# Two transformer blocks on one core: feed-forward weights split early in each attention, inner bias in the activation, modulation in two instructions

## The diff under test

The loads of the feed-forward weights move from the last iterations of an attention to iterations 0 to 5, and the splits from iterations 64 to 69 to iterations 3 to 10. The first loop iteration moves from 8 to 12, so that these iterations stand outside the loop. The bias of the inner product leaves the rest matmul and its two extra rows, and is given to the GELU instruction as a bias per partition. In the attention projections the rest matmul and the products with the low activations come last, and the wait for the low parts stands behind the first four matmuls; the inner product of the feed-forward is reordered likewise. Scale and shift of a tile, six instructions before, become a multiply and an add over the whole tile.

```diff
-def three(pe, dst, cols, acts, weights, rest_rows):
+def three(pe, dst, cols, acts, weights, rest_rows, low_done, low):
...
-    pe.matmul(dst, a_rest[0:rest_rows, :], w_rest[0:rest_rows, cols], start=True, stop=False)
     for c in range(2):
-        pe.matmul(dst, a_hi[:, c, :], w_hi[:, c, cols], start=False, stop=False)
+        pe.matmul(dst, a_hi[:, c, :], w_hi[:, c, cols], start=(c == 0), stop=False)
         pe.matmul(dst, a_hi[:, c, :], w_lo[:, c, cols], start=False, stop=False)
-        last = pe.matmul(dst, a_lo[:, c, :], w_hi[:, c, cols], start=False, stop=(c == 1))
-    return last
+    pe.wait_ge(low_done, low)
+    for c in range(2):
+        pe.matmul(dst, a_lo[:, c, :], w_hi[:, c, cols], start=False, stop=False)
+    return pe.matmul(dst, a_rest[0:rest_rows, :], w_rest[0:rest_rows, cols], start=False, stop=True)
...
-def modulate(dve, dst, src, scale, shift, t):
-
-    for c in range(3):
-        n = P if c < 2 else REST
-        for b in range(SEQS):
-            cols, seq = slice(b * L, (b + 1) * L), ds(SEQS * t + b, 1)
-            last = dve.tensor_scalar(dst[0:n, c, cols], src[0:n, c * P + b * L:c * P + (b + 1) * L],
-                                     scale[0:n, c, seq], shift[0:n, c, seq], ALU.mult, ALU.add)
-    return last
+def modulate(dve, dst, src, scale, shift, t, half, done):
...
+    dve.tensor_tensor(dst, src, rows(scale), ALU.mult).then_inc(half, 1)
+    dve.wait_ge(half, t + 1)
+    dve.tensor_tensor(dst, dst, rows(shift), ALU.add).then_inc(done, 1)
...
-        FIRST, LAST, EXTRA = 8, T - TURN, 8
-        LOADS, SPLITS = LAST, T
+        FIRST, LAST, EXTRA = 12, T - TURN, 8
...
-                    if i == LOADS:
+                    if i == 0:
                         sp.dma_start(raw_rest, w1[2 * P:C, :]).then_inc(rest_in, 16)
...
+                    if i in (1, 2):
+                        sp.dma_start(mw["raw"][:, i - 1, :], w1[(i - 1) * P:i * P, :]).then_inc(w1_in[i - 1], 16)
+                    if i in (3, 4, 5):
+                        sp.dma_start(mw["raw2"][:, PARTS[i - 3], :], w2[:, PARTS[i - 3], :]).then_inc(w2_in[i - 3], 16)
...
-                    if i == SPLITS + 1:
+                    if i == 4:
                         dve.wait_ge(rest_hi, 1)
-                        dve.tensor_tensor(mw["rest"][2 * REST:BIAS, :], raw_rest, mw["rest"][0:REST, :], ALU.subtract)
-                        dve.wait_ge(bias_hi, 1)
-                        low_bias(dve, mw["rest"][BIAS:BIAS + 2, :], raw_bias, res["hot"][BIAS:BIAS + 2, PICK:PICK + 1]).then_inc(rest_lo, 1)
-                    if i in (SPLITS + 2, SPLITS + 3):
-                        c = i - SPLITS - 2
+                        dve.tensor_tensor(mw["rest"][2 * REST:BIAS, :], raw_rest, mw["rest"][0:REST, :], ALU.subtract).then_inc(rest_lo, 1)
+                    if i in (6, 7):
+                        c = i - 6
                         dve.wait_ge(w1_hi_done, c + 1)
...
-                    if i in (SPLITS + 3, SPLITS + 4, SPLITS + 5):
-                        c = i - SPLITS - 3
+                    if i in (8, 9, 10):
+                        c = i - 8
                         dve.wait_ge(w2_hi_done, c + 1)
...
-                    if i == SPLITS:
-                        act.wait_ge(rest_in, 32)
+                    if i == 3:
+                        act.wait_ge(rest_in, 16)
                         act.activation(mw["rest"][0:REST, :], raw_rest, ACT.Copy).then_inc(rest_hi, 1)
-                        act.activation(mw["rest"][REST:2 * REST, :], raw_rest, ACT.Copy)
-                        act.activation(mw["rest"][BIAS:BIAS + 2, :], raw_bias, ACT.Copy).then_inc(bias_hi, 1)
-                    if i in (SPLITS + 1, SPLITS + 2):
-                        c = i - SPLITS - 1
+                    if i == 4:
+                        act.activation(mw["rest"][REST:2 * REST, :], raw_rest, ACT.Copy).then_inc(rest_hi, 1)
+                    if i in (5, 6):
+                        c = i - 5
                         act.wait_ge(w1_in[c], 16)
-                        act.wait_ge(rest_lo, 1)
...
-                    if i in (SPLITS + 2, SPLITS + 3, SPLITS + 4):
-                        c = i - SPLITS - 2
+                    if i in (7, 8, 9):
+                        c = i - 7
                         act.wait_ge(w2_in[c], 16)
+                        if c:
+                            act.wait_ge(rest_hi, 2)
+                            act.wait_ge(rest_lo, 1)
...
             @block.scalar
             def _(act):
-                for u in range(2):
-                    for j in range(GROUP):
-                        last = act.activation(x_rest[u][BIAS:BIAS + 2, j * P:(j + 1) * P], res["ident"][BIAS:BIAS + 2, :], ACT.Copy, bias=1.0, scale=0.0)
-                    last.then_inc(s["init"], 1)
...
-                            act.activation(hid[:, m % 3, :], hp[m % 3][:, :], ACT.Gelu_apprx_tanh).then_inc(s["gelu"], 1)
+                            act.activation(hid[:, m % 3, :], hp[m % 3][:, :], ACT.Gelu_apprx_tanh, bias=res["b1"][:, l, m:m + 1]).then_inc(s["gelu"], 1)
...
-                    dst, rest = hp[m % 3][:, :], BIAS + 2
-                    pe.matmul(dst, w1_rest[0:rest, cols], x_rest[u][0:rest, :], start=True, stop=False)
+                    dst = hp[m % 3][:, :]
                     for c in range(2):
-                        pe.matmul(dst, w1_hi[:, c, cols], x_hi[u][:, c, :], start=False, stop=False)
+                        pe.matmul(dst, w1_hi[:, c, cols], x_hi[u][:, c, :], start=(c == 0), stop=False)
+                        pe.matmul(dst, w1_lo[:, c, cols], x_hi[u][:, c, :], start=False, stop=False)
+                    if m == 0:
+                        pe.wait_ge(s["xlo"], 2 * GROUP * (g + 1))
+                    for c in range(2):
                         pe.matmul(dst, w1_hi[:, c, cols], x_lo[u][:, c, :], start=False, stop=False)
-                        last = pe.matmul(dst, w1_lo[:, c, cols], x_hi[u][:, c, :], start=False, stop=(c == 1))
+                    last = pe.matmul(dst, w1_rest[0:BIAS, cols], x_rest[u][0:BIAS, :], start=False, stop=True)
```

More of the change, by code:

```diff
@@ L150, in normalise, with per_sequence, rows @@
     return act.activation(xn[:, :].unsqueeze(1), res["x"][:, ds(t, 1), :], ACT.Identity, bias=res["nb"][:, ds(t, 1)], scale=res["rs"][:, ds(t, 1)])
-def modulate(dve, dst, src, scale, shift, t):
-    for c in range(3):
-        n = P if c < 2 else REST
-        for b in range(SEQS):
-            cols, seq = slice(b * L, (b + 1) * L), ds(SEQS * t + b, 1)
-            last = dve.tensor_scalar(dst[0:n, c, cols], src[0:n, c * P + b * L:c * P + (b + 1) * L],
-                                     scale[0:n, c, seq], shift[0:n, c, seq], ALU.mult, ALU.add)
-    return last
+def modulate(dve, dst, src, scale, shift, t, half, done):
+    def per_sequence(a):
+        return a.rearrange("p c (b q) -> p c b q", b=SEQS)
+    def rows(a):
+        return a[:, :, ds(SEQS * t, SEQS)].unsqueeze(3).broadcast_to([P, 3, SEQS, L])
+    dst, src = per_sequence(dst[:, :, :]), per_sequence(src[:, 0:3 * P].rearrange("p (c n) -> p c n", c=3))
+    if shift is None:
+        dve.tensor_tensor(dst, src, rows(scale), ALU.mult).then_inc(done, 1)
+        return
+    dve.tensor_tensor(dst, src, rows(scale), ALU.mult).then_inc(half, 1)
+    dve.wait_ge(half, t + 1)
+    dve.tensor_tensor(dst, dst, rows(shift), ALU.add).then_inc(done, 1)
 def statistics(dve, res, s, bn, mv, idle, column, t):
@@ L225, in _ @@
         sp.dma_start(res["hot"][BIAS:BIAS + 2 * SEQS, :], w["hot"]).then_inc(oh_in, 16)
+        for l in range(2):
+            sp.dma_start(res["b1"][:, l, :], w[f"fc1_b{l}"]).then_inc(oh_in, 16)
     @block.scalar
@@ L255, in _ @@
         pe.wait_ge(condT_done, 2)
-        pe.wait_ge(ones_done, 2)
+        pe.wait_ge(ones_done, 8)
         for l in range(2):
@@ L282, in _ @@
         dve.memset(condT[REST:REST + 1, 2, :], 1.0).then_inc(ones_done, 1)
-        dve.memset(res[f"adapt0{SCALE_MSA}"][:, 2, :], 0.0).then_inc(ones_done, 1)
         dve.wait_ge(exp_done, 1)
@@ L307, in _ @@
     def _(pool):
+        for l in range(2):
+            for part in (SCALE_MSA, SHIFT_MSA, SCALE_MLP, SHIFT_MLP):
+                if (l, part) != (0, SHIFT_MSA):
+                    pool.memset(res[f"adapt{l}{part}"][:, 2, :], 0.0).then_inc(ones_done, 1)
         pool.memset(res["mhalf"][:, :], -0.5).then_inc(rs_done, 1)
@@ L315, in _ @@
             pool.tensor_tensor(res["nb"][:, tiles], res["nm"][:, tiles], res["rs"][:, tiles], ALU.mult).then_inc(rs_done, 1)
-    return {"feat_read": (feat_read, 2), "hot": (oh_in, 16), "gates": (gate_out, 64)}
+    return {"feat_read": (feat_read, 2), "hot": (oh_in, 48), "gates": (gate_out, 64)}
 def attention_tensors(k):
@@ L334, in mlp_tensors @@
     made = {"rest": k.sb("w1_rest", [P, FF], F32R)}
-    made["hi"], made["rest_raw"] = k.split("w1_hi", [P, 2, FF])
+    made["hi"] = k.sb("w1_hi", [P, 2, FF], F32R)
     made["lo"], made["raw"] = k.split("w1_lo", [P, 2, FF])
```

(30 more changed lines are left out.)

## What the kernel has to compute

```python
def _L0_cond_ref(x, c, w_mod, b_mod, w_qkv, b_qkv, g_q, g_k, w_proj, b_proj, w1, b1, w2, b2):
    mod = jax.nn.swish(c) @ w_mod + b_mod
    sh_msa, sc_msa, g_msa, sh_mlp, sc_mlp, g_mlp = jnp.split(mod, 6, axis=1)
    xn = _ln(x) * (1 + sc_msa[:, None, :]) + sh_msa[:, None, :]
    qkv = xn @ w_qkv + b_qkv
    ...
    q = _ln(q, g_q)
    k = _ln(k, g_k)
    attn = jax.nn.softmax(jnp.einsum('bhqd,bhkd->bhqk', q, k) * HD ** (-0.5), axis=-1)
    o = jnp.einsum('bhqk,bhkd->bhqd', attn, v)
    o = o.transpose(0, 2, 1, 3).reshape(B, N, H) @ w_proj + b_proj
    x = x + g_msa[:, None, :] * o
    xn2 = _ln(x) * (1 + sc_mlp[:, None, :]) + sh_mlp[:, None, :]
    h = jax.nn.gelu(xn2 @ w1 + b1, approximate=True)
    x = x + g_mlp[:, None, :] * (h @ w2 + b2)
    return x
```

## Baseline

| What | Value |
|---|---|
| time, median of 3 runs | 2386.03 us (2386.03 to 2386.07) |
| profiled execution: its time, its span | 2381.42 us, 2379.6 us |
| busy of the span: TensorE, VectorE, ScalarE, GpSimd | 92%, 72%, 56%, 39% |
| first attention, 200 to 500 us: the same, busy us of 300 | 300.00, 260.53, 263.85, 218.25 |
| first feed-forward, 800 to 1000 us: busy us of 200 | 184.19, 145.55, 64.86, 70.24 |
| second attention, 1500 to 1750 us: busy us of 250 | 243.28, 187.75, 198.32, 77.73 |
| drain of the first attention, 640 to 660 us: TensorE busy of 20 us, clock | 12.01, 0.68 |
| drain of the second attention, 1820 to 1830 us: TensorE busy of 10 us, clock | 6.22, 0.50 |

### Profiler output for the unedited kernel

The page is one execution under the profiler, slowest core; times in us unless marked ns, Lnnn a source line. Parts: engine busy times, 40 slices in busy tenths (PEclk is TensorE's granted clock), DMA queues, the critical chain, the costliest instruction groups (busy, mean ns, idle before and its releaser), DMA issues. The chain is left out here.

```text
span 2379.6 us, 69938 instructions
## 1 busy us (share of the span) xinstructions
PE 2191.7 (92%) x23831; PEld 1954.2 (82%) x23831; DVE 1710.5 (72%) x4384; ACT 1330.6 (56%) x3122; POOL 923.1 (39%) x1949
## 2 busy tenths in 40 slices
PE   8699999999959999999968999999997799999998
PEld 5489999999848887888857898888896688888887
DVE  6378888888756777777775777777776566666665
ACT  1488888888743333333327777777786433333332
POOL 2267777777622333333331333333332222222221
PEclk9899999999969999999989999999998799999999
DMA  7000000000200000000100000000011011111101
GB/s 257 24 16 19 19 19 19 19 19 19 63 20 11 21 21 20 11 19 20 42 16 7 19 17 15 17 17 17 15 40 39 13 41 40 40 40 40 35 24 50
DMA packets 63845, 72.73 MB, mean 31 GB/s; under 512 B 6702, under 2 KB 62082, under 8 KB 63752
## 3 DMA queue, kind: packets, MB, share of 16 engines
q1 hardware_dynamic: 63176, 70.92, 10.6%
q10 hardware_dynamic: 576, 0.59, 0.1%
HBM read 60.57 MB, written 10.91 MB: 30 GB/s over the span
## 5 line engine op out<-in xcount | busy, mean ns | idle before, releaser
L1326 PE MATMUL mg_yp<-w_hi,mg_h_hi 128*128 128x288 f32 x1152 | 345.6, 300 | 34.6 <-DVE mg_upd L1219 23.6
L1283 ACT ACTIVATE mg_x_hi<-mg_xs 128x256 fp32r<-128x256 f32 x128 | 53.5, 418 | 563.4 <-DVE mg_xs L159 563.4
L1230 DVE CAST mg_h_hi<-mg_hid 128x512 fp32r<-128x512 f32 x288 | 136.6, 474 | 294.9 <-ACT mg_hid L1298 292.5
L1327 PE MATMUL mg_yp<-w_lo,mg_h_hi 128*128 128x288 f32 x1152 | 339.5, 295 | 0.0
L1328 PE MATMUL mg_yp<-w_hi,mg_h_lo 128*128 128x288 f32 x1152 | 338.4, 294 | 0.0
L1157 POOL TENSOR_TENSOR mg_x_lo<-mg_xs,mg_x_hi 128x256 fp32r<-128x256 f32 x128 | 94.2, 736 | 509.3 <-ACT mg_x_rest L1285 509.3
L1326 PEld LDWEIGHTS mg_yp<-w_hi,mg_h_hi 128*128 128x128 f32 x1152 | 216.1, 188 | 68.3 <-DVE mg_upd L1219 30.8
L1298 ACT ACTIVATE mg_hid<-mg_hp 128x512 f32<-128x512 f32 x288 | 163.1, 592 | 125.4 <-PE mg_hp L1317 123.9
L1315 PE MATMUL mg_hp<-mg_x_hi,w_hi 128*128 128x512 f32 x576 | 227.9, 396 | 0.0
L1316 PE MATMUL mg_hp<-mg_x_lo,w_hi 128*128 128x512 f32 x576 | 227.1, 394 | 0.0
L1317 PE MATMUL mg_hp<-mg_x_hi,w_lo 128*128 128x512 f32 x576 | 226.2, 393 | 0.0
(11 more groups left out here) (180 smaller groups left out, 5840.4 us busy)
## 6 DMA issues: line engine op xcount, KB each, us to landing
at_gate<-gate SPq DMA_DIRECT2D x256, 72.0 KB, 2.6
mg_gate<-gate SPq DMA_DIRECT2D x64, 288.0 KB, 4.2
x<-in_x SPq DMA_DIRECT2D x8, 1152.0 KB, 13.3
out_x<-x SPq DMA_DIRECT2D x16, 576.0 KB, 5.2
mod_wm<-in_mod_w SPq DMA_DIRECT2D x4, 864.0 KB
w_lo_raw<-in_fc_w SPq DMA_DIRECT2D x6, 432.0 KB, 3.9
w_lo_raw<-in_fc_w SPq DMA_DIRECT2D x4, 576.0 KB, 4.3
wqkv_rest<-qkv_rows SPq DMA_DIRECT2D x128, 6.8 KB
```

The costliest lines, as they stand in the source:

```text
L1326: pe.matmul(dst, h_hi[:, r, cols], w2_hi[:, m, :], start=(m == 0), stop=False)
L1327: pe.matmul(dst, h_hi[:, r, cols], w2_lo[:, m, :], start=False, stop=False)
```

## Forecast, written ahead of the run

TensorE, busy for 92% of the span, was taken as the bound, with only its idle and half-speed time to win: 2386 - 40 (drains) - 30 (steady waits) + 6 (splits in the fill) = 2322 us, range 2298 to 2352 us.

## Measured

The kernel now needs 3.5% less time.

The kernel takes 2303.4 us, the median of four runs (2295.03 to 2303.66), where it took 2386.03 us. The ratio is 0.9646, with a 95% interval of 0.9624 to 0.9667. The predicted 2322 us was 18.6 us too high; the range of 2298 to 2352 us holds the measured time.

What follows compares the result with a forecast made beforehand.

Steps and rivals of the forecast that it cites:

- the drains: End of each attention up to the feed-forward's first inner product: 20 us to be won per attention, 40 in all.
- the steady waits: First feed-forward and second attention: TensorE's waits for GpSimd's low part, h_lo and o_rest, 30 of 33.6 us to be won.
- the wait for VectorE's update (upd): First feed-forward: TensorE's 11.9 us of waiting behind upd were said to stay.
- gaps that the splits leave in TensorE's timeline: End of each attention: moving the splits returns about 7 us before two transposes and some 3 us of smaller gaps.
- a clock that stays up longer: End of each attention: the clock, 0.68 in this stretch, kept up longer may give 4 us.
- the start of the feed-forward: After each attention: no writes of ones, a later wait for the low part, faster modulation of four tiles, 2 us each.
- The fill: Start of each attention: the moved splits meet a ScalarE soon at 88% busy; charged 3 us per attention, 6 in all.
- The slower ending: Both attentions: eight split pieces cost TensorE 3 us an iteration and its clock, 48 us; about 2400 us, chance 0.05 slower.

## Review

### Why the direction and the range held, and which terms were wrong

**The sum and the result.** The prediction took 40 us from the two drains and 30 us from waits in the steady state, and charged 6 us for splitting the weights while the pipeline fills. The stages of the traces gave 34.5 us, 49.4 us and 7.5 us. The direction and the main mechanism, waits that trail VectorE's modulation, were right; that the total came within 19 us of 2303.4 us is in part luck, as the drains were put too high and the steady waits too low.

**The main cause.** The kernel became 82.6 us faster mostly because VectorE scales and shifts a tile in two instructions, 1.11 us (551 + 558 ns), in place of six, 1.59 us. With this alone the kernel before fell from 2385.87 to 2337.97 us, 47.9 us, and the first feed-forward, the second attention and the second feed-forward took 46.2 us less together, where the whole change took 44.0 us off them. With the six instructions put back into the finished kernel, the loop placed so that VectorE's stalls of the last section did not come, it took 2354.68 us, 51.3 us more than 2303.4 us. VectorE is not the busiest engine, but its modulation stands ahead of ScalarE's split, GpSimd's low part, the next GELU and VectorE's own later work, and TensorE waits at the end of each of these chains. An instruction's time is far from proportional to its elements here: one of 64 elements took 336 ns and one of 384 elements 551 ns. The Trainium skill, VectorE: DVE Perf Modes, section "The TRN2 errata", says that a fixed latency falls on each VectorE operation that reads SBUF, so that one large tile pays it once and many small ones each time; its table has a fixed term for a source in PSUM too, from which these two instructions read. The trace agrees that there is a large fixed part.

**The steady waits: right mechanism, term too small.** The prediction named TensorE's waits for GpSimd's low part, for the low part of the hidden values (h_lo) and for VectorE's remainder of the attention's output (o_rest), and took 30 us of their 33.6 us. The three stages behind the first attention gave 44.0 us, or 49.4 us without the 5.4 us that the splits cost the second attention in their new place. The step that failed is that the second feed-forward was left out of the sum, and that the wait for VectorE's update (upd) was said to stay. The second feed-forward gave 8.8 us: its wait for upd fell from 11.8 to 6.8 us, and its wait for h_lo from 3.6 us to nothing. The second attention gave 17.7 us without the splits, where 12.1 us of waits for o_rest had been counted. In the first feed-forward the wait for upd did stay in the finished kernel (11.9 us before, 11.4 us after), but with the shorter modulation alone it fell to 6.3 us. The modulation lies ahead of that wait too: it stands ahead of the update in VectorE's own order, and ScalarE does the tile's split before the GELU that VectorE needs before the update. The late wait (for the low parts, now behind the first four matmuls of a product) then lets TensorE arrive there sooner and wait longer: with it put back in front, the wait for GpSimd returned with 11.0 us, but the one for upd fell to 6.9 us, and the stage lost only 6.0 us. The late wait is worth 13.6 us in all (2317.01 us without it).

**The bias in the activation had a price that was not in the sum.** The GELU took 591 ns before and 682 ns after in the first feed-forward; ScalarE had room for it (169 us busy of 460 between 720 and 1180 us), and no run here isolates it. A bound can be read: with the late wait undone, the finished kernel's feed-forwards took 512.0 and 497.2 us, but 508.5 and 495.2 us with the shorter modulation as the only change. So the parts by which these two kernels differ there, the bias in the GELU and the new order of the matmuls among them, gained nothing in the feed-forwards and cost 3.5 and 2.0 us. The Trainium skill, ScalarE: Activation LUTs, section "What ACT_TABLE_LOAD costs", gives about 93 ns for a bias that is read per partition; the trace agrees with 91 ns.

**The drains: size nearly right, reasons partly wrong.** The prediction gave 20 us to each drain: 10 us for gaps that the splits leave in TensorE's timeline, 4 us for a clock that stays up longer, and 6 us for the start of the feed-forward. They gave 20.3 and 14.2 us. The clock was the mis-sized term in the first: the same matmuls kept TensorE busy for 8.8 us less there, at a mean clock of 0.85 in place of 0.71; in the second it was 2.6 us, at 0.77 in place of 0.68. TensorE's idle time, for which 16 us a drain had been counted, fell by 11.3 and 11.6 us. The place of the splits explains less than the prediction said. With the splits put back alone, the drains grew by 8.9 and 6.2 us, about 9 us of it again time that TensorE was busy longer at a lower clock, and the gaps of 3.67 and 4.32 us came back as 2.49 and 0.69 us. Of the other 19.4 us, the shorter modulation alone gave 2.5 us, and undoing the late wait cost 3.9 us. The remaining 13 us are not shown by a run. The trace of the kernel before offers work that the same change removes: ScalarE's copy of the bias rows (1.16 us) and VectorE's low part of them (2.00 us), the 5.37 us in which ScalarE waited for VectorE to have read the raw rest rows, since they lay in the buffer that ScalarE was to write next, and the writes of ones (1.69 us). The six microseconds for the start of the feed-forward were too many: in the first drain, from the attention's last product to the first inner product, the time fell by 3.3 us. VectorE now waits there for a bias load, 1.7 us beyond the transposes that it needs.

**The fill: about right.** The prediction charged 6 us for splitting while the pipeline fills. With the splits back in the drain the attentions became 2.1 and 5.4 us shorter, 7.5 us. In the second, TensorE's clock had a part in it: from 20 to 40 us into the stage it was 0.78 and 0.88 in the finished kernel, and 1.00 with the splits back in the drain. So the move gave 15.1 us in the drains, took 7.5 us, and was worth 9.5 us in measured time (2312.88 against 2303.4 us), not the 22 us of the prediction.

**The slower ending** that the prediction feared, with every piece delaying TensorE by 3 us an iteration, did not come: the first attention took 1.2 us longer.

The three parts that were undone one at a time add up to 74.4 us (51.3 for the modulation, 13.6 for the late wait and 9.5 for the splits), 8.2 us less than the whole; parts that act on the same waits need not add up. What is left, the bias, the buffers and the order of the matmuls, was not run alone.

### What to carry to other kernels

When an engine with spare time sits early in a chain that several engines follow in order, count what its instructions add to every wait behind it, not only to the one that names it: 0.48 us a tile was worth about 50 us here. Moving work out of a drain pays what it cost there less the price of its new place (15.1 less 7.5 us), and more than half of what it cost there was not a gap but TensorE's lower clock (about 9 of 15.1 us): compare the engine's busy time for the same matmuls, and not only its waits. When an experiment lengthens a loop or the code ahead of it, look at the instruction queue before its time is believed (34 packets against 9, and 19.4 us here).

### What had not been expected of the hardware

Where a loop lies in VectorE's code changed the time by 19.4 us. With six modulation instructions and twelve unrolled iterations ahead, VectorE stood 16.3 us for "issue" in the first feed-forward while the instruction queue moved 34 packets; with four unrolled iterations fewer it did not stand at all and the queue moved 9. The Trainium skill, Runtime: NRT & Kernel Launch, section "Instruction fetch mechanics", says that a taken branch to code outside the window held on chip has to fetch it before going on. The trace fits this: the stalls came in five of the stage's loop turns, 2.6 us at most at a time. The stalls reached TensorE as five gaps of 4.8 to 5.0 us; in the second half of the one from 849.3 to 854.2 us the granted clock fell to 0.50, and stayed there for 6.8 us. How long the code may be before this happens, no run here shows.
